# The start of the second feed-forward stage moved into the attention's last pairs and the stage's first units

## The edit

Batch 0's prelude for ffn(1) is spread over the attention's pairs 9 to 14, in PSUM bank 2 between the queries; its q and k parts are stored and the first two stacks loaded during pairs 13 to 15. At the attention's end the maxima of unit 0 are interleaved with the last value products. Batch 1's second half of outputs and its prelude are spread over units 0 to 10 of ffn(1), also in bank 2, so that the exponentials of units 0 to 9 alternate between two banks instead of three. The operations and their sizes stay the same. DVE, which works on maxima two units ahead, names its places by the unit whose maxima it takes.

```diff
         av = carve([B, NT, AD])
-        Q_S_AT = max(at[0], 5 * T + T // 2)
-        at[0] = Q_S_AT
+        qkf = carve([2, T])
+        parts = [carve([3, T], BF16)]
+        Q_S_AT = at[0]
         q_s = carve([2, 2, T])
+        parts.append(carve([3, T], BF16))
         at[0] = Q_S_AT + 6 * T
...
-        qkr = carve([2, T])
         at[0] = Q_S_AT
         stack = carve([NB, 2, T], BF16)
+        at[0] += 3 * T // 2
         v_unit = carve([NB, NT, 32])
-        parts = carve([2, 3, T], BF16)
         v_all = carve([UNITS, NT, FD])
         o_unit = carve([2, HALF])
...
-        GATE_BANK = [6, 1]
+        GATE_BANK = [6, 1, 2, 2]
         Y_BANK = [0, 1, 5, 6]
-        PROJ_BANK = [(2, 3, 4, 5, 6, 7)] * 3 + [(0, 1, 2, 7, 0, 1)]
+        PROJ_BANK = [(2, 3, 4, 5, 6, 7)] * 2 + [(2, 2, 2, 2, 1, 2), (2,) * 6]
         T_BANK = [5, 6]
         Q_BANK = 2
...
+        def exp_bank(u, t):
+            return t % 2 if isinstance(u, int) and UNITS <= u < UNITS + SIDE_UNITS else EXP_BANK[t]
+        def exp_before(u, t):
+            bank = exp_bank(u, t)
+            own = [s for s in range(t) if exp_bank(u, s) == bank]
+            last = u - 1 if isinstance(u, int) else u
+            return (own or [s - TB for s in range(TB) if exp_bank(last, s) == bank] or [-TB])[-1]
         HB = FH // NB + 1
...
+                        if ph == 1 and isinstance(i, int) and SIDE_UNITS - 1 <= i * NB + g <= SIDE_UNITS + 1:
+                            store_part(B + 1, 1, i * NB + g - SIDE_UNITS + 1)
...
+                        if pg == 14:
+                            store_part(B, 0, 2)
                         if not (last and k == 1):
                             build_q_s((k + 1) % 2, pg + 1)
                         if not last:
                             nxt = pl + k + 2
                             load_wq(k, pg + 2, nxt % PAIRS if isinstance(nxt, int) else nxt)
+                        if pg == 13:
+                            store_part(B, 0, 0)
+                            store_part(B, 0, 1)
+                        if pg == 14:
+                            sp.wait_ge(parts_stored, 16 * 2 * len(PRODUCTS) * (B + 1))
+                            sp.wait_ge(stacks_clear, 4)
+                            for g in range(NB // 2):
+                                load_stack(g, UNITS // NB, g)
                 for b in range(B):
                     body(b, 0, False)
...
+                def first_batch(pg, t):
+                    for c, at_rest, at_third in ((0, (12, 3), (12, 8)), (1, (12, 5), (13, 1)),
+                                                 (2, (13, 3), (13, 9)), (3, (13, 5), (14, 2))):
+                        if (pg, t) == at_rest:
+                            rest(B, c)
+                        if (pg, t) == at_third:
+                            third(B, c)
+                    if (pg, t) == (B * PAIRS - 1, 2):
+                        clear_low_stacks()
...
+                def first_batch(pg, t):
+                    if (pg, t) == (9, 3):
+                        norm_std(2 * B, 0)
+                    if (pg, t) in ((9, 9), (9, 14)):
+                        norm_T_half(2 * B, 0, 0 if t == 9 else 1, Q_BANK)
+                    if (pg, t) == (10, 9):
+                        hidden(B)
+                    if (pg, t) == (11, 2):
+                        gate_exp(B)
+                    for c, at_1, at_2 in ((0, (12, 1), (12, 7)), (1, (12, 3), (13, 0)), (2, (13, 1), (13, 7)), (3, (13, 3), (14, 0))):
+                        if (pg, t) == at_1:
+                            part_1(B, c)
+                        if (pg, t) == at_2:
+                            part_2(B, c)
...
+            def second_half(u, t):
+                f, n = B + 1, 2 * B + 1
+                if (u, t) == (4, 3):
+                    norm_std(n, 1)
+                if (u, t) == (4, 15):
+                    norm_T_half(n, 1, 0, 2)
+                if (u, t) == (5, 5):
+                    norm_T_half(n, 1, 1, 2)
+                if (u, t) == (5, 11):
+                    hidden(f)
+                if (u, t) == (6, 5):
+                    gate_exp(f)
+                for c, at_1, at_2 in ((0, (7, 9), (8, 5)), (1, (7, 15), (8, 7)), (2, (8, 9), (9, 7)), (3, (8, 15), (9, 9))):
+                    if (u, t) == at_1:
+                        part_1(f, c)
+                    if (u, t) == at_2:
+                        part_2(f, c)
...
+            def second_half(u, t):
+                f, n = B + 1, 2 * B + 1
+                if (u, t) == (5, 4):
+                    add_out(B - 1, 1, 2)
+                if (u, t) == (5, 6):
+                    norm_stats(n, 1)
+                if (u, t) == (6, 2):
+                    norm_apply(n, 1)
+                if (u, t) == (8, 1):
+                    gating_in(f, 1)
+                    gating_ranks(f, 1)
+                if (u, t) == (8, 4):
+                    gating_norm(f, 1)
+                if u == 8 and t >= 4:
+                    mix(f, 1, (t - 4,))
+                for c, place in enumerate(((9, 2), (9, 5), (10, 2), (10, 5))):
+                    if (u, t) == place:
+                        project_qk(f, 1, c)
+                for g, place in enumerate(((11, 1), (11, 4))):
+                    if (u, t) == place:
+                        project_v(f, 1, g)
             def recip_0(ph, g):
...
+                def first_batch(pg, t):
+                    if (pg, t) == (9, 2):
+                        norm_stats(2 * B, 0)
+                    if (pg, t) == (9, 4):
+                        norm_apply(2 * B, 0)
+                    if (pg, t) == (10, 14):
+                        gating_in(B, 0)
+                    if (pg, t) == (11, 0):
+                        gating_ranks(B, 0)
+                    if (pg, t) == (11, 3):
+                        gating_norm(B, 0)
+                        mix(B, 0, (0,))
+                    if (pg, t) == (11, 5):
+                        mix(B, 0, (1,))
+                    if (pg, t) == (11, 6):
+                        mix(B, 0, (2, 3))
+                    for c, place in enumerate(((11, 9), (11, 14), (12, 9), (12, 14))):
+                        if (pg, t) == place:
+                            project_qk(B, 0, c)
...
+                a_evac(pg, NS - 4)
+                a_recip(pg, NS - 2)
+                a_evac(pg, NS - 3)
+                a_recip(pg, NS - 1)
                 o_evac(pg, PAIRS - 1, 0)
-                for t in range(NS - A_LAG, NS):
-                    a_evac(pg, t)
...
-                    for t in range(3):
+                    for t in range(2):
                         maximum(0, i0, t)
-                    gating_in(B + 1, 1)
-                    maximum(0, i0, 3)
-                    gating_out(B + 1, 1)
-                    maximum(0, i0, 4)
-                    project_qk(B + 1, 1, 0)
-                    project_qk(B + 1, 1, 1)
-                    maximum(0, i0, 5)
-                    project_qk(B + 1, 1, 2)
-                    project_qk(B + 1, 1, 3)
-                    maximum(0, i0, 6)
-                    project_v(B + 1, 1, 0)
-                    maximum(0, i0, 7)
-                    project_v(B + 1, 1, 1)
-                for g in range(1, NB):
-                    maxima(g, i0, False)
-                with dve.Fori(1, HB) as i:
+                    project_v(B, 0, 0)
+                    for t in range(2, 4):
+                        maximum(0, i0, t)
+                    project_v(B, 0, 1)
+                    for t in range(4, 6):
+                        maximum(0, i0, t)
+                    o_evac(B * PAIRS - 1, PAIRS - 1, 1)
+                    for t in range(6, NT):
+                        maximum(0, i0, t)
+                    for t in range(NT):
+                        maximum(1, i0, t)
+                        if t == 0:
+                            max_transpose(0, i0)
+                        if t == 5:
+                            add_out(B - 1, 0, 0)
+                for u in range(2, 3 * NB if ph else NB):
+                    maxima(u % NB, i0 + u // NB, False)
+                with dve.Fori(3 if ph else 1, HB) as i:
                     for g in range(NB):
                         maxima(g, i + i0, False)
                 for i in range(HB, UNITS // NB):
...
-                bank = EXP_BANK[t]
-                before = max([s for s in range(t) if EXP_BANK[s] == bank] + [max(s for s in range(TB) if EXP_BANK[s] == bank) - TB
-                                                                             if t < 3 else -TB])
-                pe.wait_ge(probs_ready, TB + TB * u + before + 1)
+                bank = exp_bank(u, t)
+                pe.wait_ge(probs_ready, TB + TB * u + exp_before(u, t) + 1)
+                if isinstance(u, int) and u == UNITS:
+                    if t == 0:
+                        pe.wait_ge(x_ready, 2 * B + 3)
+                    if t == 1:
+                        pe.wait_ge(v_ready, 2 * B + 1)
```

(190 more changed lines are left out.)

185 lines of the change are left out of this document (86 added, 99 removed).

## The computation

```python
x = L0_attn_x                                    # (2, 1024, 128)
x = x + 0.5 * ffn(layernorm(x))                  # first feed-forward stage
x = x + attn(layernorm(x))                       # 16 heads of 64, causal, one shared key/value head, a null key
x = x + 0.5 * ffn(layernorm(x))                  # second feed-forward stage

def ffn(h):                                      # 16 heads of 8, 4 experts
    logits = relu(h.mean(axis=1) @ Wg1 + bg1) @ Wg2 + bg2
    weights = softmax of the top 2 logits, 0 elsewhere    # one row for each batch
    q, k, v = (h @ (sum over e of weights[e] * W[e]) + bias for W in (Wq, Wk, Wv))
    return softmax(q k^T / sqrt(8)) v @ Wo + bo
```

## The kernel as it stood

| | |
|---|---|
| time, three runs | 1326.4, 1330.35, 1460.52 us; median 1330.35 |
| the profiled execution: its own time, its span | 1325.41 us, 1323.7 us |
| busy over the span: PE, DVE, ACT, POOL | 89%, 81%, 69%, 26% |
| DMA mean | 53 GB/s |
| mean granted clock of TensorE | 0.959 |

### Profiler output for the unedited kernel

The page is one execution under the profiler, slowest core; times in us unless marked ns, Lnnn a source line. Parts: engine busy times, 40 slices in busy tenths (PEclk is TensorE's granted clock), DMA queues, the critical chain, the costliest instruction groups (busy, mean ns, idle before and its releaser), DMA issues. The chain is left out here.

```text
span 1323.7 us, 33144 instructions
## 1 busy us (share of the span) xinstructions
PE 1180.9 (89%) x10992; PEld 495.5 (37%) x10992; DVE 1073.0 (81%) x1749; ACT 918.3 (69%) x1943; POOL 343.3 (26%) x777
## 2 busy tenths in 40 slices
PE   4499999999987999999989999997869999999996
PEld 3122222222244555555565555554722222222222
DVE  6899999999986677766736777666489999999996
ACT  3189999988955666666635666665328999998893
POOL 4400000002002455544424555445220000000200
PEclk9689999999997999999999999998968999999998
DMA  4711122443111000000000000000333122244312
GB/s 101 226 43 50 55 64 61 89 85 79 48 45 27 20 20 19 20 19 20 20 19 19 20 20 19 20 18 1 99 92 93 47 58 60 61 89 85 85 41 64
DMA packets 53811, 70.06 MB, mean 53 GB/s; under 512 B 21264, under 2 KB 31440, under 8 KB 53712
## 3 DMA queue, kind: packets, MB, share of 16 engines
q1 hardware_dynamic: 53712, 68.75, 20.9%
HBM read 37.79 MB, written 22.54 MB: 46 GB/s over the span
## 5 line engine op out<-in xcount | busy, mean ns | idle before, releaser
L925 DVE TENSOR_REDUCE neg_max<-ps 128x1 f32<-128x1024 f32 x512 | 591.6, 1217 | 23.2 <-PE ps L1197 21.4
L761 ACT ACTIVATE arena<-ps 128x512 f32<-128x512 f32 x1024 | 545.4, 598 | 83.0 <-PE ps L1212 70.7
L1212 PE MATMUL ps<-arena 50*128 50x512 bf16 x1024 | 322.8, 387 | 15.5 <-ACT arena L761 9.9
L1228 PE MATMUL ps<-arena 128*32 128x256 f32 (+1 forms) x3584 | 315.8, 424 | 8.7 <-ACT arena L761 3.1
L1197 PE MATMUL ps<-arena 48*128 48x512 bf16 x1024 | 297.5, 396 | 14.9 <-DVE neg_max L925 13.9
L1001 DVE TENSOR_REDUCE a_neg_max<-ps 128x1 f32<-128x129 f32 (+7 forms) x256 | 192.9, 753 | 130.8 <-PE ps L1335 130.4
L688 ACT ACTIVATE arena<-ps 128x64 f32<-128x64 f32 (+7 forms) x256 | 104.5, 408 | 172.4 <-PE ps L1349 170.3
L682 ACT ACTIVATE arena<-ps,a_neg_max 128x129 f32<-128x129 f32 (+7 forms) x256 | 189.4, 740 | 33.1 <-DVE a_neg_max L1001 32.0
L1329 PE MATMUL ps<-arena 64*128 64x321 f32 (+7 forms) x512 | 192.1, 456 | 7.6 <-ACT arena L682 5.1
L596 POOL TENSOR_SCALAR arena<-arena,a_rsum 128x128 f32<-128x128 f32 (+7 forms) x256 | 190.7, 745 | 18.3
L1331 PE MATMUL ps<-arena 64*128 64x320 f32 (+7 forms) x512 | 191.9, 456 | 0.0
(11 more groups left out here) (120 smaller groups left out, 920.3 us busy)
## 6 DMA issues: line engine op xcount, KB each, us to landing
arena<-stack_dram SPq DMA_DIRECT2D x128, 192.0 KB, 3.3
stack_dram<-arena SPq DMA_DIRECT2D x48, 256.0 KB, 3.7
o_dram<-arena SPq DMA_DIRECT2D x32, 256.0 KB, 2.1
arena<-arena SPq DMA_DIRECT2D x32, 256.0 KB, 3.6
arena<-o_dram SPq DMA_DIRECT2D x30, 256.0 KB, 4.2
arena<-max_dram SPq DMA_DIRECT2D x256, 1.0 KB
x<-in_L_attn_x SPq DMA_DIRECT2D x2, 512.0 KB, 4.8
max_dram<-max_T SPq DMA_DIRECT2D x64, 8.0 KB, 1.6
```

The costliest lines, as they stand in the source:

```text
L761: nc.scalar.activation(probs[:, t, :], ps[:, EXP_BANK[t], :], ACT.Exp, scale=F_SCALE).then_inc(probs_ready, 1)
L925: nc.vector.tensor_reduce(neg_max[:, g, t:t + 1], ps[:, bank:bank + 2, :].rearrange("p a b -> p (a b)"), AX, ALU.max, negate=True).then_in ...
L1212: ins = nc.tensor.matmul(ps[:, bank, :], stack[rows, g, 1, kt * P:(kt + 1) * P], stack[rows, g, 0, h * HALF:(h + 1) * HALF], start=True, s ...
L1228: ins = nc.tensor.matmul(ps[row:row + 32, PV_BANK, cols], v_unit[:, g, t // 2, :], probs[:, t, cols], start=j == 0 and c0 == 0 and g % 2 == 0,
```

## Timing with the edit

The kernel needs nearly the same time, 0.44% less.

The changed kernel took 1322.71 us (median of 9 runs, 1319.22 to 1323.97) and the kernel before 1327.71 us in runs beside it: a ratio of 0.9956, with a 95% interval of 0.9940 to 0.9971. It is faster by 0.44%, 5.8 us (5.0 by the medians), 0.33 to 0.39 of what was forecast. One run of the kernel before, 1460.52 us, was disturbed and is left out of the ratio.

What follows compares the result with a forecast made beforehand. The prediction took a serial handover between the attention and ffn(1) to bound the kernel where the change acts. It summed -49 + 11 + 20 + 3 = -15 us, from about 1328 to 1313 us, range 1296 to 1331.

Steps and rivals of the forecast that it cites:

- the gap between the attention and the second feed-forward stage: From the attention's last copy to ffn(1)'s first score tile: 73.5 us becomes about 24, so about 49 us leave.
- the lost bank: In the units, two banks instead of three remove the buffer hiding ACT's table loads and copies: 3 us.
- the price of the units: In ffn(1)'s units, returned work was charged 20 us and two banks instead of three 3 us.
- the overlap of PE's and DVE's work: In the units, 16 us of DVE meet about 17 us of PE, not fully coinciding: 20 us charged.
- The maxima with the work among them: Between attention and ffn(1): eight reductions of 1.13 us, with about 5 us of other work.
- the 3 us for a low clock: Between attention and ffn(1): 3 us for a low clock after PE's pause, where it was 0.70 before.
- 7 us of latency of the rows of maxima: Before ffn(1)'s first score tile: latency of the rows of maxima, 993.65 - 986.6 = 7 us.
- The attention's term: In the attention's pairs 9 to 14, with some slack, the returned work was charged 11 us.
- The way in which the forecast said it could end slower: In pairs and units, unready waits at 17 or so places each stall 1.5 to 2 us: about 1345 us; slower, chance 0.07.

## Looking back

### Why the prediction was wrong

Forecast was a fall by 15 us, from about 1328 to 1313; measured was a fall by 5.8 us (0.9956, 0.9940 to 0.9971), to 1322.71. The sum was -49 us in the gap between the attention and the second feed-forward stage, +11 in the attention's pairs, +20 for work and +3 for the lost bank in units 0 to 9. The direction was right, and so was the exchange that it rests on: a serial gap gets shorter and the loops get longer. **The step that failed is the price of the units, 23 us, of which the overlap of PE's and DVE's work and the bank were the mis-sized parts; 35.0 us were measured.**

**The main cause of the small gain: what left the gap came back nearly whole.** From the attention's last maximum to the first exponential it took 83.6 us before and 29.0 after, 54.6 less. Pairs 9 to 12 took 133.4 us instead of 120.0, and units 0 to 9 took 132.1 instead of 97.1. With batch 1's part alone put back ahead of unit 0 the gap was 65.6 us, units 0 to 9 took 99.6, and the kernel 1325.94 us: that half moved 36.6 us out and 32.5 in, and is worth 3 to 5 us.

**The gap was under-sized, by 5.6 us.** From the attention's last copy to the first score tile 24 us were forecast and 23.5 measured. Not counted was that the last copy now comes 5.1 us after the last maximum instead of 9.5. That 24 and 23.5 agree so well is in part luck. The maxima with the work among them took 13.9 us, as forecast (9 + 5), but the 3 us for a low clock weren't paid, as the clock was 1.00. The last 9.6 us, forecast as 7 us of latency of the rows of maxima, went to the output tiles of batch 1's first half, which the forecast had left out of the gap and for which the first score tile waits.

**The attention's term was nearly right.** 11 us forecast, 13.4 measured (11.9 to 13.4 in the profiles of kernels with the same attention). Pair 9 took 6.3 us more than before, pair 11 4.2, pair 12 1.8 and pair 10 1.1. The clock was 0.91 in pair 9, which took 36.3 us; with the same work and a clock of 1.00 it took 34.9, so 1.4 of the 13.4 us are the clock's.

**The units' term: 23 us forecast, 35.0 measured.**

- The prediction let 16 us of DVE meet 17 us of PE and charged 20 for both. In this change they mostly don't meet, as they stand in different units: the kernel takes the statistics of all of a batch's tiles at once, behind the last output tile, so the tiles are in units 0 to 3 and DVE's work is in units 4 to 9. (The reference normalizes each token by itself; only the gate's mean needs the whole batch. A norm for each tile was not tried.) A tile is 1.98 + 0.41 = 2.39 us of PE in the chain, 9.6 us for four. Units 1 to 3 took 12.70 us each: 9.63 before, 0.70 for the bank, and 2.37 left for the tile. With 7 of 8 products left out of each tile (1.73 us of PE) they fell by 1.6 us each. Units 4 to 9 took 81.1 us instead of 57.4; less 5.0 for the bank in these six, the prelude costs 18.7 us there. Tiles and prelude together are about 28 us, where 20 had been charged.
- The bank was charged with 3 us for ten units. In the kernel before with two banks everywhere and no work moved, units 1 to 3 took 10.33 us each instead of 9.63, units 4 to 9 10.4 instead of 9.6, and the kernel 1369.83 us instead of 1327.9. That is 0.7 to 0.8 us for each unit, 7 to 8 for ten. Unit 0 gives 1.1 us of all this back: in the kernel before it ran at a clock of 0.74 and took 10.75 us, in the changed kernel at 1.00.
- TensorE's clock was not in the sum as a cost of the units. It was granted 0.71 in unit 4 and 0.78 in unit 7, which is a stretch at 1.2 GHz in each. Unit 7 took 15.8 us so, and 13.5 us at a clock of 1.00 with the same work in it, once with the square roots of the norms left out and once with the tiles' products left out: about 2.3 us of the 18.7. But in both of those runs unit 0 fell to 0.78 and 0.76, where it is 1.00 in the changed kernel, so a stretch at 1.2 GHz moved and none was saved. What decides where it falls is open. What unit 4's stretch costs wasn't isolated. The Trainium skill ("TensorE: Matmul & The Clock Gate", HAM oscillation) tells of a kernel in which TensorE's waits for DMA drop its clock, so that the work behind each wait starts slow. This case's trace agrees, with waits for DVE and ACT in place of DMA: in unit 4 the clock fell behind two waits for DVE of 1.09 and 0.52 us, and 8 records of the value products then took 1.01 us, 0.57 elsewhere.

**The way in which the forecast said it could end slower**, that each of some 17 places stalls the whole pipeline for 1.5 to 2 us more, didn't come in that size: pairs and units together took 14 us more than charged, of about 32. Of the units only 4 and 7 stand out; 5, 6, 8 and 9 took 11.0 to 12.6 us. Cutting DVE's statistics and normalization in the units into pieces of two tiles gave nothing (1323.74 us, and 132.6 us for the ten units). Unit 4 has two waits that stand for each other: without ACT's table loads it took 16.9 us, with 3.6 us less of DVE work 16.7 us, with both in place 17.6, or 16.4 in the run without the tiles' products.

ACT's table load was 1.28 us each time. The Trainium skill ("ScalarE: Activation LUTs", What ACT_TABLE_LOAD costs) puts a load at 1283 ns and a drain of 1380 ns beside it, 2.66 us for a switch. This trace agrees with the load and shows no drain: the exponential followed 0.01 us behind the load, so the two switches around a square root cost 2.9 us with the root itself.

Two differences of the profiles aren't the change's. The attention began at 403.2 us instead of 400.9, but kernels with the same first stage began it at 402.2 to 406.1. Pair 8 took 56.2 us instead of 54.6, but 56.2 with nothing changed in the attention, and 54.6 with the whole change in it but for the square roots.

### What to carry to other kernels

Work that fills a gap only gains what the place that it goes to has to spare. Before it is moved into a loop, take from the loop's row the idle time of each engine: here PE and DVE had about 3%, and 32.5 of 36.6 us came back. Work of two engines overlaps only where both pieces can stand in the same iteration; if one is made to wait for the other, their costs add. A buffer given up for side work has its own price for each iteration, which one run with nothing else changed will tell. And before a shorter stretch is put down to an edit, look at the same stretch in runs that left it alone.

### What the runs showed that had not been expected

- A third PSUM bank for the exponentials is worth 0.7 us of a 9.6 us unit (28.9 to 31.0 us for three units), although no engine gets more work and PE, DVE and ACT are busy 97%, 97% and 91% with three banks. Why it is worth so much wasn't looked into.
- The same work took 15.8 and 13.5 us in unit 7, and 12.9 and 15.4 us in unit 0, in different profiles, as the clock fell or did not. Each profile of the kernels with batch 1's work in the units had two such stretches in its first ten units: in units 4 and 7, or in units 0 and 4. So leaving out 1.9 us of DVE work, which took unit 7 from 15.8 to 11.8 us, is worth only the 1.7 us against the 13.5 us at a clock of 1.00.
